# One table of places for the side jobs of a causal attention layer: every job gets its own place per engine

## What was changed

The four tables per stage become one table per engine whose entries are (stage, position), so that a job may also cross from one stage into another, and nearly all places are new. Cut to the tables, the order of GpSimd's work, and one line of code that follows the order of the projections (that order stays q, q_swap, k, k_swap); the rest only replaces `p == at[...]` by `(g, p) == TABLE[...]`.

```diff
-PE_AT = [{"q": 0, "q_swap": 4, "k": 6, "k_swap": 10},
-         {"w_o": 4},
-         {"xn2_T": 1, "gate0": 4, "up0": 5, "gate1": 7, "up1": 9, "gate2": 10},
-         {"up2": 0, "down0": 4, "down1": 5, "down2": 6, "down3": 7}]
-DVE_AT = [{"q": 1, "q_swap": 5, "k": 7, "turn1": 10, "k_swap": 10},
-          {"norm1": 0, "back": 1, "add_x": 5, "spread": 6, "means": 7, "centre0": 9, "centre1": 10},
-          {"gate0": 6, "up0": 6, "gate1": 8, "up1": 9, "turn0": 10},
-          {"gate2": 0, "up2": 1, "add_y": 8, "norm0": 9}]
-POOL_ORDER = [["causal0", "causal1", "part0", "causal2", "part1", "max", "part2"],
-              ["causal0", "part0", "causal1", "causal2", "part1", "part2", "root2", "max"],
+PE_AT = {"q": (0, 0), "q_swap": (0, 4), "k": (0, 6), "k_swap": (0, 10), "w_o": (1, 4), "xn2_T": (2, 2), "gate0":
+         (2, 4), "up0": (2, 6), "gate1": (2, 8), "up1": (2, 8), "gate2": (3, 0), "up2": (3, 1), "down0": (3, 4),
+         "down1": (3, 5), "down2": (3, 5), "down3": (3, 8), "xn_T": 0, "v": 6}
+DVE_AT = {"q": (0, 0), "q_swap": (0, 5), "k": (0, 6), "turn1": (0, 8), "k_swap": (0, 10), "norm1": (0, 9),
+          "back": (1, 1), "add_x": (1, 5), "spread": (1, 6), "means": (1, 7), "centre0": (1, 10), "centre1": (1,
+          10), "gate0": (2, 5), "up0": (2, 5), "gate1": (2, 5), "up1": (2, 8), "turn0": (2, 10), "gate2": (3,
+          0), "up2": (3, 1), "add_y": (3, 5), "norm0": (3, 7)}
+POOL_ORDER = [["causal0", "causal1", "causal2", "q_sum", "q_rest", "q_last", "max"],
+              ["causal0", "causal1", "causal2", "k_sum", "k_rest", "root2", "max", "k_last"],
               ["causal0", "causal1", "causal2", "max"],
               ["causal0", "causal1", "causal2", "max"]]
-ACT_AT = [{"max": 3, "q0": 7, "q1": 9},
-          {"max": 3, "values": 1, "k0": 2, "k1": 6},
-          {"max": 3, "xn2_T": 2, "tanh0": 5, "tanh1": 8},
-          {"max": 3, "tanh2": 0}]
+STAGES = ["sum", "rest", "last"]
+ACT_AT = {"max": 2, "q0": (0, 8), "q1": (0, 10), "values": (0, 9), "k0": (1, 8), "k1": (1, 10), "xn2_T": (2, 2),
+          "tanh0": (2, 4), "tanh1": (2, 6), "tanh2": (3, 0), "xn_T": 4, "v": 6}
...
             def rotate(b, n):
 
-                dve.wait_ge(proj_done, 4 * b + n + 1)
+                turn = n if isinstance(b, int) and b == 0 else PROJ_TURN.index(n)
+                dve.wait_ge(proj_done, 4 * b + turn + 1)
...
-                        if job.startswith("part") and not last:
-                            split_rot(b + 1, g, int(job[-1]))
+                        if job[2:] in STAGES and not last:
+                            split_rot(b + 1, "qk".index(job[0]), STAGES.index(job[2:]))
```

More of the change, by code:

```diff
@@ L84, in layer_kernel @@
+ACT_AT = {"max": 2, "q0": (0, 8), "q1": (0, 10), "values": (0, 9), "k0": (1, 8), "k1": (1, 10), "xn2_T": (2, 2),
+          "tanh0": (2, 4), "tanh1": (2, 6), "tanh2": (3, 0), "xn_T": 4, "v": 6}
 def layer_kernel(nc, X_d, w_proj_d, w_ffn_d, ident_d, const_d, out_d):
+    PROJ_TURN = sorted(range(4), key=lambda n: PE_AT[("q", "q_swap", "k", "k_swap")[n]])
     F32, BF16, I32 = mybir.dt.float32, mybir.dt.bfloat16, mybir.dt.int32
@@ L298, in body @@
                 for g in range(G):
-                    u, at = b * G + g, PE_AT[g]
+                    u = b * G + g
                     for p in range(POS):
@@ L330, in body @@
                             max_T(u)
-                        if not last and g == 0:
-                            if p == at["q"]:
+                        if not last:
+                            if (g, p) == PE_AT["q"]:
                                 if not first:
@@ L335, in body @@
                                 project(b + 1, 0)
-                            if p == at["q_swap"]:
+                            if (g, p) == PE_AT["q_swap"]:
                                 pe.wait_ge(mtc_done, u + 1)
                                 project(b + 1, 1)
-                            if p == at["k"]:
+                            if (g, p) == PE_AT["k"]:
                                 pe.wait_ge(rot_done, 4 * (b + 1) + 1)
                                 project(b + 1, 2)
-                            if p == at["k_swap"]:
+                            if (g, p) == PE_AT["k_swap"]:
                                 pe.wait_ge(rot_done, 4 * (b + 1) + 2)
                                 project(b + 1, 3)
-                        if g == 1 and not first:
-                            if p == at["w_o"]:
+                        if not first:
+                            if (g, p) == PE_AT["w_o"]:
                                 pe.wait_ge(mtc_done, u + 1)
                                 w_o(b - 1)
-                        if g == 2 and not first:
-                            if p == at["xn2_T"]:
+                            if (g, p) == PE_AT["xn2_T"]:
                                 xn2_T(b - 1)
-                            if p == at["gate0"]:
+                            if (g, p) == PE_AT["gate0"]:
                                 pe.wait_ge(mtc_done, u + 1)
@@ L355, in body @@
                                 gate_up(b - 1, 0, 0)
-                            if p == at["up0"]:
+                            if (g, p) == PE_AT["up0"]:
                                 gate_up(b - 1, 0, 1)
-                            if p == at["gate1"]:
+                            if (g, p) == PE_AT["gate1"]:
                                 pe.wait_ge(gated_done, NC * (b - 1) + 1)
                                 gate_up(b - 1, 1, 0)
-                            if p == at["up1"]:
+                            if (g, p) == PE_AT["up1"]:
                                 pe.wait_ge(h_done, NC * (b - 1) + 1)
                                 gate_up(b - 1, 1, 1)
-                            if p == at["gate2"]:
+                            if (g, p) == PE_AT["gate2"]:
                                 pe.wait_ge(gated_done, NC * (b - 1) + 2)
                                 gate_up(b - 1, 2, 0)
-                        if g == 3 and not first:
-                            if p == at["up2"]:
+                            if (g, p) == PE_AT["up2"]:
                                 pe.wait_ge(h_done, NC * (b - 1) + 2)
@@ L371, in body @@
                             for i in range(NB):
-                                if p == at[f"down{i}"]:
+                                if (g, p) == PE_AT[f"down{i}"]:
                                     down(b - 1, i)
                         if g >= 2 and first:
-                            if p == 4:
+                            if p == PE_AT["xn_T"]:
                                 xn_T(g)
-                            if p == 6:
+                            if p == PE_AT["v"]:
                                 pe.wait_ge(mtc_done, u + 1)
@@ L608, in body @@
                 for g in range(G):
-                    u, at = b * G + g, DVE_AT[g]
+                    u = b * G + g
                     for p in range(POS):
@@ L620, in body @@
                                               ALU.mult).then_inc(const_done, 1)
-                        if g == 0:
-                            if not first and p == at["turn1"]:
-                                turn_pair(b - 1, 1)
[L624 to L628, removed]
+                        for n, name in enumerate(("q", "q_swap", "k", "k_swap")):
+                            if not last and (g, p) == DVE_AT[name]:
+                                rotate(b + 1, n)
@@ L629, in body @@
+                        if not first:
+                            if (g, p) == DVE_AT["turn1"]:
+                                turn_pair(b - 1, 1)
+                            if (g, p) == DVE_AT["norm1"]:
                                 normalise(b - 1, 1)
-                            if p == at["back"]:
+                            if (g, p) == DVE_AT["back"]:
                                 turn_back(ALL, 2 * b)
-                            if p == at["add_x"]:
+                            if (g, p) == DVE_AT["add_x"]:
@@ L633, in body @@
                                 add_x(b - 1)
-                            if p == at["spread"]:
+                            if (g, p) == DVE_AT["spread"]:
                                 spread2(b - 1)
-                            if p == at["means"]:
+                            if (g, p) == DVE_AT["means"]:
                                 means2(b - 1)
                             for half in range(2):
-                                if p == at[f"centre{half}"]:
+                                if (g, p) == DVE_AT[f"centre{half}"]:
@@ L640, in body @@
                                     centre2(b - 1, half)
                         for c in range(NC):
-                            if not first and f"gate{c}" in at:
-                                if p == at[f"gate{c}"]:
+                            if not first:
+                                if (g, p) == DVE_AT[f"gate{c}"]:
                                     hidden_gate(b - 1, c)
-                                if p == at[f"up{c}"]:
```

(25 more changed lines are left out.)

## The program it belongs to

```python
x = x + attn(layernorm(x))      # rotary Q and K, causal softmax(Q K^T / sqrt(8)) V, then W_o
x = x + ffn(layernorm(x))       # (silu(h W_gate^T) * (h W_up^T)) W_down^T, 384 hidden, int32 weights / 127
```

## The kernel as it stood

| what | value |
|---|---|
| time, median of 3 | 268.27 us (267.87 to 268.46) |
| profiled execution: its own time, its span | 268.24 us, 266.4 us |
| mean granted TensorE clock | 0.949 |
| TensorE matmul busy | 213.5 us (80%) |
| VectorE busy | 170.1 us (64%) |
| ScalarE busy | 121.8 us (46%) |
| GpSimd busy | 110.4 us (41%) |
| DMA packets of the main queue, share of 16 engines over the span | 23.4% |
| chain that ended last | PE 48%, DVE 13%, POOL 13%, issue 11%, DMA 6%, ACT 6% |

### Profiler output for the unedited kernel

One profiled execution on the slowest core, in us unless ns is written; L12 is line 12 of the kernel. 1 busy time (PEld: TensorE's weight loads), 2 busy tenths in 40 slices (PEclk: granted clock), 3 DMA queues, 4 the chain that ended last, 5 costly groups with the idle time before them and its releaser, 6 DMA issues.

```text
span 266.4 us, 4847 instructions
## 1 busy us (share of the span) xinstructions
PE 213.5 (80%) x1534; PEld 113.9 (43%) x1534; DVE 170.1 (64%) x357; ACT 121.8 (46%) x247; POOL 110.4 (41%) x207
## 2 busy tenths in 40 slices
PE   7467886088949996978999978689988887998795
PEld 2222433035526442543474435334744543462365
DVE  1744999036446679575776796757765996630664
ACT  4016316065527555454364555543644745377031
POOL 7894025964522265552222655522222343042210
PEclk9995999759979999799999999999999999999889
DMA  6704740030632020306422203064222000001001
GB/s 183 227 0 101 195 64 0 0 120 2 184 61 64 2 63 2 121 2 183 60 52 55 63 0 120 0 185 57 52 50 65 2 1 4 0 4 39 0 0 42
DMA packets 16787, 16.16 MB, mean 61 GB/s; under 512 B 1889, under 2 KB 15425, under 8 KB 16769
## 3 DMA queue, kind: packets, MB, share of 16 engines
q1 hardware_dynamic: 16769, 15.93, 23.4%
HBM read 8.59 MB, written 6.95 MB: 58 GB/s over the span
## 4 chain that ended last, share of the span: by engine, by line
PE 48%; DVE 13%; POOL 13%; issue 11%; DMA 6%; ACT 6%; SPq 1%; POOLq 1%; ACTq 0%; DVEq 0%
PE o L232 11%; PE st L218 8%; PE misc L284 6%; PE nat L205 6%; DVE m_row L485 5%; PE nat L200 3%; ACT pT L753 3%; PE misc L292 3%; PE misc L259 3%; POOL xn L940 2%; POOL rstd L931 2%; DMA k_scr<-parts 2%; DMA kx<-k_scr 2%; DMA qx<-mT 2%; POOL rest L918 1%
## 5 line engine op out<-in xcount | busy, mean ns | idle before, releaser
L485 DVE TENSOR_REDUCE m_row<-nat 128x1 f32<-128x512 f32 (+3 forms) x176 | 106.7, 635 | 59.4 <-PE nat L205 58.8
L753 ACT ACTIVATE pT<-st 128x512 f32<-128x512 f32 x160 | 91.4, 593 | 74.4 <-PE st L218 73.0
L218 PE MATMUL st<-qx,kx 128*128 128x512 bf16 (+3 forms) x256 | 63.1, 311 | 12.3 <-ACT pT L753 10.9
L205 PE MATMUL nat<-kx,qx 128*128 128x512 bf16 (+3 forms) x256 | 64.8, 309 | 0.0
L908 POOL TENSOR_SCALAR_AFFINE_SELECT pT<-pT 128x512 f32<-128x512 f32 (+1 forms) x80 | 42.3, 551 | 47.6 <-ACT pT L753 47.6
L200 PE MATMUL nat<-mask,ident 128*128 128x128 bf16 (+2 forms) x176 | 44.2, 251 | 7.8 <-DMA kx<-k_scr 3.8
L232 PE MATMUL o<-pT,v_aug 128*32 128x256 f32 (+3 forms) x512 | 38.6, 443 | 0.0
L218 PEld LDWEIGHTS st<-qx,kx 128*128 128x128 bf16 x256 | 22.7, 100 | 35.3 <-ACT pT L753 20.2
L894 POOL CAST m_pad<-m_row 128x16 bf16<-128x16 f32 x16 | 3.7, 229 | 69.8 <-DVE m_row L485 44.2
L200 PEld LDWEIGHTS nat<-mask,ident 128*128 128x128 bf16 x176 | 17.7, 100 | 29.6 <-issue 12.9
L205 PEld LDWEIGHTS nat<-kx,qx 128*128 128x128 bf16 x256 | 24.4, 100 | 10.3 <-issue 2.2
(11 more groups left out here) (98 smaller groups left out, 208.8 us busy)
## 6 DMA issues: line engine op xcount, KB each, us to landing
qx<-q_scr SPq DMA_DIRECT2D x9, 192.0 KB
kx<-k_scr SPq DMA_DIRECT2D x9, 192.0 KB
q_scr<-parts SPq DMA_DIRECT2D x3, 384.0 KB, 2.4
k_scr<-parts SPq DMA_DIRECT2D x3, 384.0 KB, 2.6
qx<-q_scr SPq DMA_DIRECT2D x3, 384.0 KB
kx<-k_scr SPq DMA_DIRECT2D x3, 384.0 KB
x_sb<-in_x SPq DMA_DIRECT2D x1, 768.0 KB, 8.1
q_scr<-parts SPq DMA_DIRECT2D x3, 256.0 KB, 2.5
```

Source lines behind the costliest of these rows:

```text
L205: mm = pe.matmul(o3[:, a, :], qx[:, h, P * j:P * j + P], kx[:, h, 0:w], start=False, stop=True, skip_group_check=True)
L218: mm = pe.matmul(st_b[ST_SEQ[g * NS + i]][:, c:c + T - P * kb], kx[:, h, P * kb:P * kb + P], qx[:, h, P * kb:T], start=True, stop=True)
L485: dve.reduce_max(m_row[:, g % 2, NB * a0 + j:NB * (a0 + n - 1) + j + 1:NB], nat_b[NAT_SEQ[g * NN + i]][:, 0:n * w].rearrange("p (a k) -> p ...
L753: act.activation(pT[:, g % 2, i, 0:w], st_b[ST_SEQ[g * NS + i]][:, 0:w], ACT.Exp, scale=SCALE).then_inc(exp_done, 1)
```

## Timing with the edit

Run time went down by 9.5%.

| | before | after |
|---|---|---|
| time, median of 4 | 268.37 us (267.87 to 269.16) | 243.23 us (242.16 to 243.51) |
| ratio after / before | | 0.9049 (0.902 to 0.9079, 95%) |
| profiled execution: time, span | 268.24, 266.4 us | 242.16, 240.4 us |
| mean granted TensorE clock | 0.949 | 0.986 |
| TensorE matmul busy | 213.5 us (80%) | 201.5 us (84%) |

The change takes 25.1 us off, outside the predicted range. The other engines do what they did before; TensorE waits less, and spends less of its time at the lower clock.

A forecast was written before the change was run, and what follows sets the result against it. TensorE was taken to bound the kernel, with idle time to win in stage 1. The sum was 268.3 - 6 (batches 1 and 2) - 0.7 (batch 3) - 0.5 (batch 0) + 1 (VectorE's waits) = 262.1 us, range 258.5 to 266.7.

The forecast's parts named there:

- W_o waits behind K's cast on ScalarE: Stage 1, batches 1 and 2: cast k0 stands ahead of the maxima's copy, so W_o waits 2.0 us in each.
- the wait for K's load: Batch 0: this 3.8 us wait shrinks by about 0.5 us, as the maxima's copy, ahead of the stores, comes earlier.
- 6 us were forecast for them from K's split: Stage 1: about 2.0 + 1.0 us removed in each of batches 1 and 2, from W_o's and the second norm's waits.
- the root ahead of the last split and the transposes one position later: Stage 1 into 2: second norm's transposes wait up to 2.1 us for root2; both moves belong to the 6 us gain.
- the earlier turn and divisions: Batch 3, which splits nothing: perhaps 0.7 us gained from them.
- VectorE waiting at position 5 for work of position 8: Stages 2 (gate1) and 3 (add_y): VectorE waits for TensorE's later work; charged only 1 us in all.
- The strongest counter-argument: Late stage 1 maxima behind q_last and VectorE's lag stall TensorE 1.5 us in six stages; slower was given 0.11.
- the forecast's bad case: Stalls of 9 us in all against a gain of 7, for 270 us; slower was given 0.11.
- nothing can be won there: Stage 0 of batch 2: TensorE is busy 12.96 of 13.10 us, so no gain is possible.

## Afterwards

### Why the prediction was wrong

The direction was right, and so was the reading that W_o waits behind K's cast on ScalarE; the size was not: 262.1 us were forecast (258.5 to 266.7), 243.2 us measured, a gain of 6.2 us where 25.1 us came.

**The cause.** The gain is the sum of several waits of TensorE that each came from one job standing too early or too late in another engine's list. The largest is the split of K for the next batch (two casts on ScalarE, three steps on GpSimd): moved alone in the kernel before it gave 8.3 us (258.8 us against 267.1 us). Put back alone in the kernel after, the parts cost by their profiled executions 7.7 us (K's split), 5.1 us (the centring and transposes of the second norm), 2.9 us (the gates) and 2.8 us (turns and divisions), and by the ratios of the timed executions 9.7, 6.4, 3.7 and 4.7 us; the maxima's copy one position earlier was worth 4.0 us more when it was moved together with K's split. The other moves (Q's split, the rotations, add_y, the transposes of the third and fourth batch) were not tried alone.

**Batch 0: the step that failed.** The prediction gave batch 0 half a microsecond, for the wait for K's load. That wait did shrink as forecast, from 3.8 to 3.2 us, but batch 0 is 10.0 us shorter, 7.8 of them ahead of the V product of stage 1. ScalarE stood 8.0 us at its cast k0, position 2 of stage 1, because GpSimd had first to take a root and to centre the third batch (about 5 us from 46.26 us), a job that only batch 0 has; TensorE stood 8.1 us behind it. That wait, 10.9 us in total with a longest of 8.1 us, is the largest line in the very list of waits from which the smaller ones were taken. The prediction took the loop's two batches as the place of the mechanism and did not ask where the same list of jobs meets an extra one. With K's split moved alone, the piece of batch 0 from the maxima's transpose of stage 1 to the V product went from 13.3 to 6.9 us; in the kernel after it is 5.7 us, as the last part of Q's split, 1.16 us on GpSimd, also left the way.

**Batches 1 and 2: right place, undersized.** 6 us were forecast for them from K's split. They are 5.1 + 5.7 = 10.8 us shorter. Stage 1 itself did what was said (13.7 to 10.4 and 13.8 to 10.5 us), but not by K's split alone, which gave 1.5 + 1.6 us: the second norm's transposes waited 2.4 us in both batches with it (1.3 and 2.1 us before), since GpSimd's root follows a step that needs the cast k0. What made the rest are moves priced too low, at nothing, or not named. Put back alone they cost over these two batches: the second norm's places 1.3 + 2.7 us, the turns and divisions 0 + 1.3 us, the gates -0.4 + 0.7 us. For the second norm the prediction named two moves together, the root ahead of the last split and the transposes one position later. What is shown is the second: the root starts 4.0 us behind the start of stage 1's V product, no sooner than before (2.9 and 3.7 us), and its reader stands where TensorE waits 1.2 us for another job, in place of 2.4 us for the root. Against the gain, waits of 1.8 and 0.7 us for K's load came new in these batches; the prediction did not have them.

**The clock adds to a wait.** The prediction counted waits one for one. With the second norm's transposes put back, two waits of 2.4 and 2.5 us appeared, and the granted clock of those stages fell from 1.00 to 0.89: the same matmul took 0.38 us before the wait and 0.63 us after it. The two stages got 2.4 us longer each though a wait of 1.2 us and one of 0.4 us went at the same time, which leaves some 1.5 us of each for the clock. The kernel before has such a pair in itself. These rows reach from the V product of stage 0 to that of stage 1, in batch 1 and in batch 2 (window, length, busy PE, PEld, DVE, ACT, POOL, then clock, DMA share and GB/s):

```profile
96.70:111.50 14.80, 12.03 (x88) 6.32 (x87) 10.67 (x22) 7.84 (x16) 8.94 (x16) 0.88 0.28 82
150.58:163.94 13.36, 10.53 (x87) 5.60 (x86) 9.75 (x17) 7.74 (x16) 8.16 (x15) 1.00 0.23 68
```

Both hold the same waits of TensorE (2.0, 0.5 and 0.2 us); the one at the lower clock took 1.4 us longer. So a wait of this length does not always bring the clock down: with only K's split moved, waits of 2.45 and 2.44 us stood in a stretch at 0.89 in batch 1 and in one at 1.00 in batch 2. After the wait of 8.1 us of the kernel before, the clock was 0.50 for the next 4 us. The Trainium skill, "TensorE: Matmul & The Clock Gate", section "What's actually happening", says that the clock has two states, 1.2 and 2.4 GHz, that the lower one follows idleness, and that the moment of the rise varies with where the first matmul happens to lie. The traces agree on the two levels and on the fall after idle time; of the fall they show that it can vary too.

**Batch 3: undersized.** 0.7 us were forecast for the earlier turn and divisions, and it is 3.4 us shorter. It splits no K, but has gates and the second norm: put back alone, the gates cost 1.8 us there, the second norm 1.0 us and the turns 0.6 us.

**The charges against it.** VectorE waiting at position 5 for work of position 8 was charged 1 us. In one batch it waits 2.5 us at add_y and 2.3 us at the gates, and its wait for scores fell from 12.4 to 2.2 us; TensorE's wait for the row maxima is 2.5 us in all, 2.6 us before. So no cost of it shows, and the gates' new places gain: put back they made the kernel slower. That the same holds for add_y was not tried. The strongest counter-argument, that the maxima come late behind GpSimd's other jobs, did happen: TensorE's wait for them grew from 3.1 us in four places to 7.1 us in eight, longest 1.2 us. That is 4 us more of waiting, not the 9 us of the forecast's bad case.

**Stage 0.** The statement that nothing can be won there held for its window: 13.1 us before, 13.5 us after, now with a wait of 1.0 us for the maxima at its end.

### What to carry to other kernels

Take the longest single wait in the list of waits before the frequent ones, and look at what is special about its batch: a first or last pass written out with extra work can hold the largest stall. In a schedule of in-order lists, price the reader and the writer of a value together: moving ScalarE's casts alone gave nothing that can be told from none (a ratio of 0.9961, with 0.9911 to 1.0011 as its interval), the same move with GpSimd's order gave 8.3 us. A wait of TensorE can cost more than its length, since the matmuls behind it can run at the lower clock: beside waits of 2.0 to 2.5 us that was some 1.4 to 1.5 us in some stages here, and nothing in others.

### What the runs showed of the hardware

- Code that is the same in all kernels and ends at the first score matmul took between 24.4 and 26.4 us from one profiled execution to the next. In the profiled execution of the kernel before, the longer of the two there, several of its matmuls of 512 columns took 0.61 to 0.63 us where they took 0.38 to 0.39 us in the kernel after, and a power operation on GpSimd over 4 elements per partition took 1.59 us in the first and 1.04 us in the second. A difference of 2 us between two spans needs a look at where it lies.
- A job behind another in an engine's list is not passed: ScalarE's exps stood 8.0 us behind one cast of 0.63 us that waited for GpSimd. The Trainium skill, "PSUM — Partial Sum Buffer", section "Engine vs sequencer instructions", says that the queues of ScalarE, VectorE and GpSimd are strictly first in, first out; this trace agrees.
